# A first stage with a new load order, a projection in two halves and root rows in PSUM

**Trace summary.** How to read it: one execution, slowest core, us unless ns; L and a number is a source line. 1 busy time by engine, 2 the same in 40 slices (tenths; PEclk the granted TensorE clock), 3 DMA queues, 4 the chain that set the end, 5 groups by cost and what they waited for, 6 DMA issues and landing times.

```text
span 180.5 us, 2538 instructions; the slowest of 8 cores (176.5 to 180.5 us)
## 1 busy us (share of the span) xinstructions
PE 165.8 (92%) x800; PEld 133.2 (74%) x800; DVE 138.6 (77%) x264; ACT 119.1 (66%) x214; POOL 91.5 (51%) x80
## 2 busy tenths in 40 slices
PE   7999599999987999794999999989999999999981
PEld 7336388899976578673888687858888888888871
DVE  4999946899999998688269384796898587667693
ACT  3655236988455364392588387859788888888850
POOL 8317500498849977993009717642322133332193
PEclk9999756999999999999799999999999999999999
DMA  4999930097000062000481000000000880000001
GB/s 64 289 279 234 204 110 7 0 211 241 4 0 0 0 140 98 0 0 4 112 299 45 0 0 0 2 0 0 4 0 4 171 337 0 4 2 0 0 0 56
DMA packets 3839, 13.17 MB, mean 73 GB/s; under 512 B 509, under 2 KB 1021, under 8 KB 3570
## 3 DMA queue, kind: packets, MB, share of 16 engines
q1 hardware_dynamic: 3538, 11.54, 23.3%
q0 software_dynamic: 288, 1.48, 3.6%
HBM read 12.47 MB, written 0.54 MB: 72 GB/s over the span
## 4 chain that ended last, share of the span: by engine, by line
PE 63%; DVE 20%; issue 6%; DMA 3%; ACT 3%; POOL 3%; SPq 1%; DVEq 0%; POOLq 0%; ACTq 0%
PE ps L760 7%; PE ps L756 7%; PE ps L803 7%; PE ps L757 7%; PE ps L776 7%; PE ps L777 7%; DMA row_sb<-rows 3%; DVE ys L1250 3%; DVE pr L1240 3%; DVE yc L1250 2%; DVE pr L1235 2%; PE ps L546 2%; DVE hid_lo L1426 2%; PE ps L535 2%; PE ps L639 1%
## 5 line engine op out<-in xcount | busy, mean ns | idle before, releaser
L1426 DVE TENSOR_TENSOR hid_lo<-hid,hid_hi 128x496 fp32r<-128x496 f32 x63 | 48.1, 766 | 25.8 <-ACT hid_hi L1029 23.3
L1023 ACT ACTIVATE hid<-ps,start_sb 128x496 f32<-128x496 f32 x64 | 43.3, 676 | 22.7 <-PE ps L760 17.3
L434 POOL TENSOR_TENSOR h<-h,scaled 128x496 f32<-128x496 f32 x15 | 25.5, 1703 | 56.8 <-DVE scaled L1384 56.8
L1029 ACT ACTIVATE hid_hi<-hid 128x496 fp32r<-128x496 f32 x63 | 38.5, 610 | 0.0
L756 PE MATMUL ps<-hl,w_hi 128*128 128x496 f32 x64 | 26.6, 416 | 0.0
L760 PE MATMUL ps<-hl,w_hi 128*128 128x496 f32 x64 | 25.2, 393 | 0.9 <-DVE hl L1291 0.9
L776 PE MATMUL ps<-hid_hi,w_hi 128*128 128x496 f32 (+1 forms) x68 | 25.8, 379 | 0.0
L777 PE MATMUL ps<-hid_hi,w_lo 128*128 128x496 f32 (+1 forms) x68 | 25.7, 378 | 0.0
L757 PE MATMUL ps<-hl,w_lo 128*128 128x496 f32 x64 | 24.9, 390 | 0.0
L803 PE MATMUL ps<-hid_lo,w_hi 128*128 128x496 f32 x60 | 23.7, 396 | 0.8 <-DVE hid_lo L1426 0.8
L625 PE MATMUL ps<-inv_hl,y_hi 124*128 124x248 f32 x48 | 14.3, 298 | 1.8 <-POOL y_lo L391 1.8
(11 more groups left out here) (204 smaller groups left out, 341.2 us busy)
## 6 DMA issues: line engine op xcount, KB each, us to landing
cb<-comb_dram SPq DMA_DIRECT2D x8, 496.0 KB, 8.0
w_raw<-w SPq DMA_DIRECT2D x4, 512.0 KB, 20.1
w_raw<-w SPq DMA_DIRECT2D x2, 1024.0 KB, 8.0
inv_hl<-inv_parts POOLq DMA_DIRECT2D x1, 961.0 KB, 7.4
xt<-x_t SPq DMA_DIRECT2D x2, 375.0 KB, 6.6
out_t<-h SPq DMA_DIRECT2D x2, 248.0 KB, 5.2
lag_table<-lag_dft SPq DMA_DIRECT2D x1, 480.5 KB
fwd_hl<-fwd_parts POOLq DMA_DIRECT2D x1, 480.5 KB, 11.6
```

The costliest lines, as they stand in the source:

```text
L434: pool.tensor_tensor(h2[t][:], h2[t][:], scaled[e % 2][:], ALU.add).then_inc(added, 1)
L1023: act.activation(hid[j % NH][:], bank[k % 2][:, 0:TOK], ACT.Relu, bias=col(C_B1 + k)).then_inc(hid_r, 1)
L1029: act.activation(hid_hi[j % NR][:], hid[j % NH][:], ACT.Copy).then_inc(hid_h, 1)
L1426: dve.tensor_tensor(hid_lo[k % NR][:], hid[j % NH][:], hid_hi[k % NR][:].bitcast(F32), ALU.subtract).then_inc(hid_l, 1)
```

**Starting point.**

| What | Value |
|---|---|
| Time, 3 runs | median 182.54 us (181.48 to 189.73) |
| The profiled execution: span of its slowest core (7) | 180.5 us |
| Spans of the 8 cores in it | 176.5 to 180.5 us |
| Mean granted clock, median of each die | 0.961 and 0.969 |
| TensorE matmul / VectorE / ScalarE / GpSimd busy | 165.8 / 138.6 / 119.1 / 91.5 us |

**Task.**

```python
h = _L0_tok_ref(x, W, b)                      # exponential filter, 375 -> 248 positions
h = h + _L0_attn_ref(_layernorm(h), ...)
h = h + _L0_ffn_ref(_layernorm(h), ...)       # 8 experts, top 2

# _L0_attn_ref
def srms(x):
    return x / (norm(x) * d ** -0.5 + 1e-08)
def rpe_net(idx, Wp, bp, Wl, bl, Wr, br):
    h = idx @ Wp.T + bp
    for i in range(3):
        h = relu(srms(h)) @ Wl[i].T + bl[i]
    return relu(srms(h)) @ Wr.T + br
u = silu(x @ Wu.T + bu)
v = silu(x @ Wv.T + bv)
a = rpe_net(lags)
y = rfft(v, 2n) * rfft(a, 2n)
out = irfft(y, 2n)[:n]
return u * out @ Wo.T + bo
```

**Change tried.** The load order is new: only the first layer's weights, then the rows, then x; the rest of the lag weights follows. The projection weights (uv) are loaded and split in two halves, v's (h = 1) first. The row of square roots is written to PSUM, not SBUF. The last bias product has one column more, a one, so that it also yields the scale column; the four separate products and a copy are dropped. The last layer lies in two banks. The split of the weights wr moves from GpSimd to ScalarE and VectorE; the bias of the spectrum moves from GpSimd to VectorE. The rest are new orders on TensorE, ScalarE, VectorE and GpSimd, and an unused stretch of 2,688 bytes per partition in SBUF. The diff, cut to its core:

```diff
-            sp.dma_start(lagw_sb[:], lagw).then_inc(lagw_in, 16)
+            sp.dma_start(lagw_sb[:, M_L0:M_L0 + P], lagw[:, M_L0:M_L0 + P]).then_inc(lagw_in, 16)
+            sp.dma_start(row_sb[:], rows).then_inc(rows_in, 16)
             sp.dma_start(xt[0][:], x[:, 0:NB, :]).then_inc(x_in[0], 16)
-            sp.dma_start(row_sb[:], rows).then_inc(rows_in, 16)
+            sp.dma_start(row_one[:, 0:P], rows[:, R_BL + 2 * P:R_BL + 3 * P]).then_inc(row_one_in, 16)
+            sp.dma_start(lagw_sb[:, M_L0 + P:M_END], lagw[:, M_L0 + P:M_END]).then_inc(lagw_rest_in, 16)
...
-            sp.dma_start(uv_sb[:], uv).then_inc(uv_in, 16)
-            sp.dma_start(uv_first_sb[:], uv_first).then_inc(uv_first_in, 16)
+            for h in (1, 0):
+                sp.dma_start(uv_sb[:, CH * h:CH * h + CH], uv[:, CH * h:CH * h + CH]).then_inc(uv_in[h], 16)
+                sp.dma_start(uv_first_sb[:, CH * h:CH * h + CH], uv_first[:, CH * h:CH * h + CH]
+                             ).then_inc(uv_first_in[h], 16)
...
-            sp.wait_ge(uv_lo_done, 1)
+            sp.wait_ge(uv_lo_done, 2)
             sp.dma_start(w2_raw[0][:], w2[:, 0:EH]).then_inc(w2_in[0], 16)
...
-            pool.tensor_tensor(uv_sb[:], uv_sb[:], uv_first_sb[:], ALU.subtract).then_inc(uv_less, 1)
+            def less_first(h):
...
+                pool.tensor_tensor(uv_sb[:, own], uv_sb[:, own], uv_first_sb[:, own], ALU.subtract).then_inc(uv_less, 1)
+            def low_uv(h):
+                pool.wait_ge(uv_hi_done, 2 - h)
...
+            less_first(1)
...
-            pool.wait_ge(net_hw, 5)
-            pool.tensor_copy(wr_hi, lagw_sb[:, M_R:M_R + CH]).then_inc(wr_done, 1)
-            pool.wait_ge(wr_done, 1)
-            pool.tensor_tensor(wr_lo, lagw_sb[:, M_R:M_R + CH], wr_hi.bitcast(F32), ALU.subtract).then_inc(wr_done, 1)
-            pool.wait_ge(uv_hi_done, 1)
-            pool.tensor_tensor(uv_lo[:], uv_sb[:], uv_hi[:].bitcast(F32), ALU.subtract).then_inc(uv_lo_done, 1)
+            pool.wait_ge(spread_done, 1)
+            low_uv(1)
+            pool.wait_ge(lo_done, 1)
+            less_first(0)
+            pool.wait_ge(eo0_lo_done, 2)
+            low_uv(0)
...
-            pool.tensor_tensor(spec[0:1, 0], spec[0:1, 0], row_sb[:, R_BR:R_BR + CH], ALU.add).then_inc(spec_bias, 1)
...
# TensorE
+            ROWS = [HW[q // 2][0:HALF, (P + 1) * (q % 2):(P + 1) * (q % 2) + P + 1] for q in range(LQ)]
...
-                    mm = pe.matmul(HW[0][0:HALF, P * q:P * q + P], n_scale[0][:, HALF * q:HALF * q + HALF],
-                                   row_sb[:, R_BL + 2 * P:R_BL + 3 * P], start=False, stop=q == LQ - 1,
-                                   skip_group_check=True)
+                    mm = pe.matmul(ROWS[q], n_scale[0][:, HALF * q:HALF * q + HALF], row_one[:],
+                                   start=False, stop=q % 2 == 1, skip_group_check=True)
...
-            net_last(0)
             variance(0)
-            net_last(1)
+            for h in range(2):
+                net_last(h)
             for h in range(2):
                 net_last_bias(h)
+            spread_rstd(0)
             centred(1)
-            net_last_scale()
-            spread_rstd(0)
-            keep_busy(3, 4, ident)
+            keep_busy(2, 4, ident)
             variance(1)
             lag_spectrum(0)
+            v_chunk(0)
+            v_chunk(1)
             lag_spectrum(1)
-            for k in range(GROUPS):
-                v_chunk(k)
-            spread_rstd(1)
             spectrum(0)
             spectrum(1)
+            spread_rstd(1)
             spectrum(2)
             spectrum(3)
             forward(0)
-            for k in range(GROUPS, T * GROUPS):
+            for k in range(2, T * GROUPS):
                 v_chunk(k)
...
# ScalarE
-                act.activation(n_rms[:, half_of(h)], bank[4 * h][0:1, 0:LO], ACT.Sqrt).then_inc(net_rms, 1)
+                act.activation(bank[4 * h][0:1, LO:2 * LO], bank[4 * h][0:1, 0:LO], ACT.Sqrt).then_inc(net_rms, 1)
...
+            act.wait_ge(lagw_rest_in, 16)
+            act.activation(wr_hi, lagw_sb[:, M_R:M_R + CH], ACT.Copy).then_inc(wr_done, 1)
             net_in(2, 0)
...
+            uv_high(1)
             act.wait_ge(net_hw, 5)
-            act.activation(t_sq[:], bank[1][0:HALF].rearrange("p (q d) -> p q d", q=LQ), ACT.Square
-                           ).then_inc(t_sq_done, 1)
-            act.wait_ge(uv_less, 1)
-            act.activation(uv_hi[:], uv_sb[:], ACT.Copy).then_inc(uv_hi_done, 1)
+            for a in range(2):
+                act.activation(t_sq[:, 2 * a:2 * a + 2], LAST[a], ACT.Square).then_inc(t_sq_done, 1)
             act.wait_ge(t_steps, 1)
             act.activation(t_rms[:], t_ss[:], ACT.Sqrt, scale=1.0 / P).then_inc(t_rms_done, 1)
+            norm_hi(0)
             norm_in(1)
+            norm_rms(1)
+            act.preload_act_table_set("silu_and_others")
             norm_keep(1)
-            norm_rms(1)
-            norm_hi(0)
-            act.preload_act_table_set("silu_and_others")
...
             g_out(0)
-            g_out(1)
             v_silu(0)
             v_silu(1)
-            v_silu(2)
-            v_silu(3)
+            g_out(1)
             eo0_high(0)
             eo0_high(1)
             spec_out(0)
             spec_out(1)
-            norm_hi(1)
             spec_out(2)
             spec_out(3)
+            norm_hi(1)
+            v_silu(2)
+            v_silu(3)
+            uv_high(0)
...
# VectorE
-            dve.wait_ge(t_scale_mm, 1)
-            dve.tensor_copy(t_scale[:], bank[0][0:HALF, 0:LQ]).then_inc(t_steps, 1)
+            norm_xn(0)
...
             fold(0, ALU.add)
-            norm_xn(0)
+            norm_lo(0)
             fold(1, ALU.subtract)
-            norm_lo(0)
             norm_rstd(1)
             norm_spread(1)
+            dve.wait_ge(wr_done, 1)
+            dve.tensor_tensor(wr_lo, lagw_sb[:, M_R:M_R + CH], wr_hi.bitcast(F32), ALU.subtract).then_inc(wr_done, 1)
...
+            g_low(0)
             even_odd(0)
+            g_low(1)
             norm_xn(1)
...
+            dve.tensor_tensor(spec[0:1, 0], spec[0:1, 0], row_sb[:, R_BR:R_BR + CH], ALU.add).then_inc(spec_bias, 1)
             norm_lo(1)
+            products(0)
             even_odd(1)
-            products(0)
```

More of the change, by code:

```diff
@@ L101, in build @@
         lagw_sb = fb("lagw_sb", [P, M_END])
+        row_one = fb("row_one", [1, P + 1])
+        wr_hi, wr_lo = (fb(n, [P, CH], F32R)[:] for n in ("wr_hi", "wr_lo"))
         uv_sb = fb("uv_sb", [P, UV])
@@ L117, in build @@
         n_relu = in_sbuf(net)("n_relu", [P, LAGS])
-        n_rms = in_sbuf(net)("n_rms", [1, LAGS])
         net.close()
         g_lo = fb("g_lo", [P, LAGS], F32R)
-        wr_hi, wr_lo = (fb(n, [P, LAGS], F32R)[:, 0:CH] for n in ("wr_hi", "wr_lo"))
+        fb("net_end", [P, LAGS])
         n_scale = [fb(f"n_scale{l}", [1, LAGS]) for l in range(2)]
@@ L153, in second_weights @@
             w2_lo[half] = sb(f"w2_lo{half}", [P, EH, FF], F32R)
+        sb("apart", [P, 2688 // 4])
         second_weights(0)
@@ L194, in build @@
         start_in, rows_in, lagw_in, wo_in = sem("start_in"), sem("rows_in"), sem("lagw_in"), sem("wo_in")
-        uv_in, uv_first_in = sem("uv_in"), sem("uv_first_in")
+        uv_in, uv_first_in = [sem(f"uv_in{h}") for h in range(2)], [sem(f"uv_first_in{h}") for h in range(2)]
+        lagw_rest_in, row_one_in, row_one_set = sem("lagw_rest_in"), sem("row_one_in"), sem("row_one_set")
         x_in = [sem(f"x_in{t}") for t in range(T)]
@@ L206, in build @@
         net_rms, net_scale = sem("net_rms"), sem("net_scale")
-        t_scale_mm, t_sq_done, t_rms_done, t_steps, t_inv_done = (
-            sem(n) for n in ("t_scale_mm", "t_sq_done", "t_rms_done", "t_steps", "t_inv_done"))
+        t_sq_done, t_rms_done, t_steps, t_inv_done = (
+            sem(n) for n in ("t_sq_done", "t_rms_done", "t_steps", "t_inv_done"))
         t_g_done, t_fold_done = sem("t_g_done"), sem("t_fold_done")
@@ L260, in col @@
             return start_sb[:, c:c + 1]
+        LAST = [bank[1 + 4 * a][0:HALF, 0:2 * P + 2].rearrange("p (q d) -> p q d", q=2)[:, :, 0:P] for a in range(2)]
+        LAST_SCALE = [bank[1 + 4 * a][0:HALF, 0:2 * P + 2].rearrange("p (q d) -> p q d", q=2)[:, :, P] for a in range(2)]
         block = ctx.enter_context(nc.Block())
@@ L317, in _ @@
             pool.memset(ident[:], 0.0).then_inc(consts, 1)
+            pool.memset(row_one[:, P:P + 1], 1.0).then_inc(row_one_set, 1)
             pool.memset(keep_col[:], 1.0).then_inc(consts, 1)
@@ L341, in _ @@
             pool.dma_start(fwd_hl[:], fwd_parts).then_inc(fwd_hl_in, 16)
-            pool.wait_ge(uv_in, 16)
-            pool.wait_ge(uv_first_in, 16)
-            pool.tensor_tensor(uv_sb[:], uv_sb[:], uv_first_sb[:], ALU.subtract).then_inc(uv_less, 1)
+            def less_first(h):
+                pool.wait_ge(uv_in[h], 16)
+                pool.wait_ge(uv_first_in[h], 16)
```

(85 more changed lines are left out.)

**After the run.** The edit cost 3.8% of the run time.

The changed kernel took 188.89 us (median of 4 runs, 188.57 to 189.09). The ratio to the kernel before (181.48 and 182.54 us) is 1.038, with a 95% interval of 1.032 to 1.043: slower by 3.8%. The span of the slowest core rose from 180.5 to 187.1 us, and every core moved: the median of the eight core spans is 179.3 us before and 186.0 us after.

What follows compares the result with a forecast made beforehand. It took a chain through TensorE, VectorE and ScalarE to bound the first stage, with VectorE busy behind it. Products about 6 us earlier, less some 1 us, gave net 5 us: 177.6 us, range 174.8 to 181.0.

Steps and rivals of the forecast that it cites:

- the products start 6 us earlier: First batch's products, behind the first stage: the summed gains were to start them about 6 us earlier.
- 1 us of it is lost on the way to the end: Behind the first products: some 1 us lost, as even_odd(1), remaining chunks and the projection's u half lie between products.
- 1 to 2 us ahead of the first product: Spectra ahead of chunks 2 and 3, and products ahead of even_odd(1): another 1 to 2 us gained before the first product.
- the strongest way to the other side: Delayed second half (low_uv(0), chunks 2, 3) holds back u, inverse and w2 load: 184.5 us; slower by over 2%: 0.07.
- the stretched operations: First-stage VectorE work under GpSimd subtractions: n_scale rows (0.40 us each unstretched) and spread product (0.68); 1.5 us gain each.
- the lag products start with the fold: First stage: lag spectrum, at 26.10 us, no longer waits behind centred(1); fold near 21.5 us, gain 4 to 4.5 us.
- The clock: Counterweight without a price: the clock may still fall; it was 0.54 in 19.3 to 28 us.
- dropping the four scale products: First stage: tiny scale products (8 passes, 1.02 us) and a copy vanish, gaining 0.5 us.
- The early rows: First stage: earlier load of the rows gives 0.3 us at most, since VectorE's tau chain ends close behind it.

**Why the prediction was wrong.**

**The main cause of the measured outcome.** The kernel became 3.8% slower because on VectorE the first batch's products were put ahead of the second batch's even and odd sums (even_odd(1)). ScalarE's list stands still until those sums are there, and the copies of V that TensorE needs stand behind them; so TensorE idled for 5.7 us ahead of the first u product on every core, then ran for about 6 us at half clock on the slowest core, and the second batch's products started there at 53.35 instead of 45.29 us. With this swap alone, made on the kernel before, the idle stretch was 5.5 us and the time 188.5 us, nearly that of the whole change (188.89 us), against 182.33 and 183.91 us of the kernel before beside it.

**The step that failed.** My sum had two terms: the products start 6 us earlier, and 1 us of it is lost on the way to the end. On the slowest core they started 1.05 us earlier (35.88 instead of 36.93 us), and the way from there to the end grew by 7.6 us (151.2 instead of 143.6 us). The second term holds the new order of products and even_odd(1). I counted this order as a gain, part of 1 to 2 us ahead of the first product, and put "some 1 us" for what it costs later. I looked at VectorE as a busy engine, 21.15 of 22.00 us, and took it that the earlier its products begin, the earlier the stage ends. I didn't ask who waits for the operation that is put back. even_odd(1) takes 1.0 us and feeds ScalarE's high copy of it (eo_high(1)), behind which stand ScalarE's last four writes of V, and behind these on TensorE all u products and the second batch's forward transform. VectorE's busy time in the stretch then fell from 21.15 to 14.11 us. With this swap alone undone the first product starts 3.0 us later (38.90 us, slowest core), and the median of the core spans is still 2.5 us lower.

**Uv in halves.** I had named the late second half of the projection, with the late v chunks, as the strongest way to the other side, at 184.5 us, but gave only 7% to slower as a whole. It is real, but not the main cause: with the swap undone and the rest kept the kernel still took 187.89 us, the inverse transform waited 2.3 to 3.9 us for inv_hl, whose load GpSimd issues behind the late half, and a sum on VectorE took 3.84 instead of 1.09 us beside GpSimd's subtractions. The causes don't add, since they hide one another in part: by the medians of the core spans the swap alone, made on the kernel before, costs 5.3 of the 6.7 us (5.6 to 7.6 us against the two executions of the kernel before that ran beside it), and undoing it alone in the changed kernel brings back only 2.5 us. From there, putting the v chunks back ahead of the spectra brought 0.4 us (183.5 to 183.1), splitting the second half early 1.3 us (to 181.8), and loading the lag table ahead of the w1 weights 3.0 us (to 178.9); the last two of these kernels ran on another chip than the others. Of what is left when the swap is undone, the place of one load is thus more than the late half.

**The gain of the first stage.** On the slowest core the stretched operations had the sizes that I gave them: 2.18 to 0.70 us for the two n_scale rows, 2.24 to 0.67 us for the spread product. That was in part luck: before, the pair of rows took over 2 us on three cores only and 0.71 to 1.71 us on the others, and in the changed kernel the halved GpSimd subtraction stretches a step of the filter instead (1.15 instead of 0.44 us). The spread product ended 3.25 us earlier (18.03 instead of 21.28 us), but the next step of the last layer (t_rms) came only 1.4 us earlier, at 20.75 instead of 22.15 us. Its root was ready at 19.08 us; the change had put another step (xt) ahead of it on VectorE, and that one waited for TensorE until 20.16 us.

I let the lag products start with the fold, at 21.5 us. The fold started on time, at 20.62 to 22.83 us, but the lag products started at 24.89 us on the slowest core. I had written that they no longer wait behind centred(1), and that was misread: centred(1) and the variance products behind it still stand ahead of them in TensorE's list, and the change put centred(1) behind the matmuls of the spread product, from 17.26 to 19.92 us. On the slowest core the variance products, at half clock, took the 1.8 us behind the fold, and the table of the second operand another 0.6 us. I had not asked when that table lands: its load was queued behind the other loads of the stage and issued 1.78 us later than before (6.72 instead of 4.94 us), and seven of eight cores waited 0.6 to 3.1 us for it. In the kernel before none did, but there the lag products started at 25.3 us or later. In the kernel with both orders and the early second half restored, loading the table ahead of the w1 weights took the time from 184.91 to 182.32 us and the first products from 38.7 to 35.3 us (medians of the cores). That is still only 1.1 us earlier than before the change; what holds the rest of the 6 us stays open.

**The clock.** I named it as what might stand against the gain and gave it no price. In the first stage it doesn't separate the two kernels: from 15 to 35 us the mean granted clock was 0.66 on the slowest core against 0.74 before, but on the eight cores its median was 0.83 against 0.79 before. The clock that cost time was in the stage behind. In the kernel before it was 1.00 from 36 to 58 us; in the changed kernel it fell to 0.50 at the end of the 5.7 us idle stretch and came back at about 51.3 us, and the 18 u products took 6.9 us (45.20 to 52.11) instead of 4.0 us (39.09 to 43.12). The Trainium skill, page "TensorE: Matmul & The Clock Gate", section "What's actually happening", says that the clock is set by how busy the engine has been of late and has only these two values. By that rule the idle stretch takes the clock down, and the trace agrees, with 0.50 behind the stretch.

**Small terms.** I gave 0.5 us for dropping the four scale products (1.02 us) and their copy. They are gone, but no row shows that they were on the path: in the kernel before TensorE stood idle for 2.06 us behind these products, and the copy ended at 21.95 us, ahead of the root that the next step also needs (22.12 us). The early rows gave 0.07 us (first bias product at 7.50 instead of 7.57 us) where I had allowed up to 0.3 us.

**What to carry to other kernels.**

When an operation is put back in one engine's list, price it by the lists that wait for it, not by its own length: here 1 us of VectorE work, moved back by a 6 us block, held ScalarE's list, and through it TensorE. Before a gain is booked for an operand that comes earlier, ask when the other operands of the same instruction arrive, the loads above all. And test a bundle of reorderings one by one: with the two orders undone, the second half split early and one load moved ahead, the kernel came out 2.2% below the kernel before by the times (interval 1.2 to 3.3%), in runs where one core of the kernel before took some 185 us. By the medians of the core spans, 178.1 to 178.5 us against 179.0 to 180.5 us, the gain is smaller, 0.2 to 1.3%.

**What the runs showed of the hardware.**

Here an idle stretch on TensorE cost half as much again as its length: behind the 5.7 us idle the u products, at half clock, took 2.9 us more than before (6.9 against 4.0 us).

One load's time differed much between kernels, and with it how close another large load was issued. inv_hl (961 KB) landed 7.4 us after its issue where the w2 load of 1,024 KB was issued 0.66 us behind it, and 11.8 us after it in the changed kernel, where it was 0.16 us behind. In the run with the second half split early, with the w2 load issued 5.37 us behind, it landed after 6.8 us. The order of the two issues is the same in all three; that the gap is the reason was not tried by itself.

Products that read one operand from PSUM were not stretched beside GpSimd: in the changed kernel pr took 0.96 us at 40.32 us, under a GpSimd subtraction (39.97 to 41.41 us), and 0.95 us at 37.61 us, with GpSimd idle until 38.45 us. The operations eo and yc, which read both operands from SBUF, took 3.18 and 3.84 us under such subtractions instead of 1.01 and 1.09 us. The Trainium skill, page "SBUF — State Buffer", section "SBUF: two separate sides", says the same of VectorE operations with two SBUF inputs, and these rows agree.
